# Twelve tiles in the early expert table, first batch loaded part by part, gate logits in column groups

### Which function is being tuned?

```python
x = x + xattn(layernorm(x), ctx, ctx, w_proj, b_proj)     # softmax(q k^T) v, then @ w_proj.T + b_proj
z = layernorm(x)
logits = z @ Wg.T                                          # 8 experts
top_v, top_i = top_k(logits, 2)
gating = softmax(where(chosen, logits, -inf))
x = x + sum_e gating[e] * (silu(z @ W1[e].T) * (z @ W2[e].T)) @ W3[e].T
```

### Which lines change?

- The early table is made after five batches, not six, and holds twelve tiles (`KNOWN`). Six are still done in pieces (`EARLY`), the next six are the first of the loop and no longer need the last table. SyncE's padding stands behind the loads of tile 11.
- The first batch's stack parts are issued one by one as each is ready, ahead of the second batch's loads, and its low keys are made right after its inverse root.
- The logits matmuls hold `wg` (8 columns in 32, the rest zero) and move `z_t`, the four token blocks in four column groups of the array; the result is copied, transposed back (`turn_l`) and copied again.
- The slot offsets of most steps differ by a few slots. Excerpts:

```diff
-EARLY_BATCHES = 6
+KNOWN = 12
+EARLY_BATCHES = 5
-LATER = FFN_TILES - EARLY
+LATER = FFN_TILES - KNOWN
...
-AT_K_PARTS = -6
+AT_K_PARTS = -9
-AT_Q_PARTS = -6
+AT_Q_PARTS = -7
-AT_V_IN = 4
+AT_V_IN = 6
-AT_X_RES = 21
+AT_X_RES = 15
-STEP_TOP = 163
+STEP_TOP = 170
-FIRST, LAST = -27, PER * (B - 1) + 52
+FIRST, LAST = -29, PER * (B - 1) + 52
-AT_EARLY_LOAD = AT_MAX_ROW + PER - 3
+AT_EARLY_LOAD = AT_MAX_ROW + 13
...
             load_weights(0, 0)
+            sp.wait_ge(s_zero, 4)
+            sp.wait_ge(s_kh, 1)
+            k_part(0, 0, 0)
+            k_part(0, 2, 0)
+            sp.wait_ge(s_kl, 1)
+            k_part(0, 1, 1)
+            sp.wait_ge(s_mr, misc_use(0, "turn_q", 0) + 1)
+            q_part(0, 0, 0)
+            q_part(0, 1, 0)
+            sp.wait_ge(s_mr, misc_use(0, "turn_q", 1) + 1)
+            q_part(0, 2, 1)
...
             for _ in early:
                 pass
+            firm_tiles(sp, EARLY, KNOWN, (load_rows, 1), (load_expert, 0))
             sp.wait_ge(s_tab, K_EARLY_TAB + 1)
             for e in range(E):
                 first = sp.value_load(pad_tab[0:1, e:e + 1], min_val=0, max_val=E * REGION)
                 sp.dma_start(z_dram[bass.ds(first, SLOTS), :].rearrange("(s p) c -> p s c", p=P),
                              fill[:, :, :]).then_inc(f_pad, 16)
             total = tiles_in_use(sp)
-            load_expert(EARLY, EARLY // 2, 0, EARLY)
             sp.wait_ge(f_pad, 16 * E)
             sp.wait_ge(s_sc, 128 * B)
             sp.wait_ge(s_x2st, 16 * B)
             sp.wait_ge(s_pad, 32)
-            load_rows(EARLY, EARLY // 2, 0, EARLY)
-            load_expert(EARLY + 1, EARLY // 2, 1, EARLY + 1)
-            load_rows(EARLY + 1, EARLY // 2, 1, EARLY + 1)
-            later_tiles(sp, total, EARLY + 2, (load_rows, 1), (load_expert, 0))
+            firm_tiles(sp, KNOWN, FIRM_TILES, (load_rows, 1), (load_expert, 0))
+            last_tiles(sp, total, (load_rows, 1), (load_expert, 0))
...
                     if name == "logits":
-                        for t in range(NT):
-                            for k in range(2):
-                                mm = nc.tensor.matmul(misc_bank[:, t * E:(t + 1) * E], z_t[:, k, t * P:(t + 1) * P],
-                                                      wg_sb[:, k, :], start=(k == 0), stop=(k == 1))
+                        for k in range(2):
+                            for t in range(NT):
+                                mm = nc.tensor.matmul(misc_bank[32 * t:32 * t + 32, 0:P], wg_sb[:, k, :],
+                                                      z_t[:, k, t * P:(t + 1) * P], start=(k == 0), stop=(k == 1),
+                                                      tile_position=(0, 32 * t))
+                    if name == "turn_l":
+                        mm = nc.tensor.transpose(misc_bank[:, 0:P], logit_t[:, :], ident)
```

More of the change, by code:

```diff
@@ L32 @@
 EARLY = 6
-EARLY_BATCHES = 6
-assert EARLY % 2 == 0 and EARLY <= 2 * T * EARLY_BATCHES // SLOTS - (E - 1)
-LATER = FFN_TILES - EARLY
+KNOWN = 12
+EARLY_BATCHES = 5
+assert EARLY % 2 == 0 and KNOWN % 2 == 0 and EARLY <= KNOWN <= 2 * T * EARLY_BATCHES // SLOTS - (E - 1)
+LATER = FFN_TILES - KNOWN
 REGION = TOKENS + SLOTS
@@ L86 @@
 PER = H
-AT_CHOOSE = 43
+AT_CHOOSE = 44
 AT_CLEAR = -7
 AT_EXP = 8
-AT_K_HI = -20
-AT_K_IN = -26
+AT_K_HI = -19
+AT_K_IN = -25
 AT_K_LO = -9
-AT_K_PARTS = -6
-AT_MAX_ROW = 4
-AT_PICK = 49
-AT_Q_HI = -15
+AT_K_PARTS = -9
+AT_MAX_ROW = 3
+AT_PICK = 51
+AT_Q_HI = -14
 AT_Q_LO = -12
-AT_Q_PARTS = -6
+AT_Q_PARTS = -7
 AT_SCATTER = 51
-AT_V_IN = 4
+AT_V_IN = 6
 AT_WEIGH = 12
[L102 to L108, removed]
-AT_X_RES = 21
[L110 to L117, removed]
-STEP_TOP = 163
-STEP_TOP_INDEX = 164
-HALF_MISC = sorted([(-25, 'turn_q', 0), (-23, 'turn_q', 1), (8, 'max', 0), (18, 'max', 1), (26, 'max', 2), (34, 'max', 3), (36, 'heads', 0), (43, 'heads', 1), (49, 'turn', 0), (53, 'heads', 2), (57, 'heads', 3), (59, 'turn', 1), (61, 'project', 0), (63, 'project', 1), (65, 'project', 2), (67, 'project', 3), (78, 'turn_z', 1), (79, 'turn_z', 0), (80, 'logits', 0), (88, 'prefix', 0)])
-FIRST, LAST = -27, PER * (B - 1) + 52
+AT_W_HI = (1, 7, 12)
+AT_W_LO = (3, 10, 14)
+AT_W_OUT = (2, 7, 14)
+AT_X2_OUT = 40
+AT_X_BIAS = 26
+AT_X_IN = -29
+AT_X_NORM = (-17, -19, -15, -16)
+AT_X_RES = 15
+AT_X_ROOT = -18
+AT_Z_HI = 38
+AT_Z_LO = 44
+AT_Z_NORM = (37, 37, 37, 37)
+AT_Z_ROOT = 38
+STEP_LN2 = (125, 136, 139, 140, 143)
+STEP_PREP = (-98, -95, -85, -80, -80)
+STEP_SLOT = 189
+STEP_TOP = 170
+STEP_TOP_INDEX = 173
+HALF_MISC = sorted([(-23, 'turn_q', 0), (-22, 'turn_q', 1), (8, 'max', 0), (17, 'max', 1), (24, 'max', 2), (33, 'max', 3), (38, 'heads', 0), (43, 'heads', 1), (48, 'heads', 2), (53, 'turn', 0), (58, 'heads', 3), (59, 'turn', 1), (61, 'project', 0), (63, 'project', 1), (67, 'project', 2), (68, 'project', 3), (77, 'turn_z', 0), (79, 'turn_z', 1), (83, 'logits', 0), (84, 'turn_l', 0), (92, 'prefix', 0)])
+FIRST, LAST = -29, PER * (B - 1) + 52
 PIECES = 2 * HC + 1
@@ L205, in whole, with firm_tiles @@
     return step
-def later_tiles(eng, total, first, *steps):
-    with eng.Fori(0, (FIRM_TILES - first) // 2) as i:
+def firm_tiles(eng, first, end, *steps):
+    with eng.Fori(0, (end - first) // 2) as i:
         for par in range(2):
@@ L213, in later_tiles, with last_tiles @@
                 step(i * 2 + (first + par), i + first // 2, par, first + par)
+def last_tiles(eng, total, *steps):
     with eng.Fori(0, (FFN_TILES - FIRM_TILES) // 2) as i:
@@ L274, in build @@
         wp_sb = sb("wp_sb", [P, 2, W])
-        wg_sb = sb("wg_sb", [P, 2, E])
+        wg_sb = sb("wg_sb", [P, 2, 4 * E])
         fill = sb("fill", [P, SUB, ROW])
@@ L305, in build @@
         shift2 = sa("shift2", [P, NT])
+        logit_t = sa("logit_t", [P, P])
         logit = sa("logit", [P, NT, E])
@@ L326, in build @@
         used = sa("used", [P, E])
-        cmp5 = sa("cmp5", [P, LATER, E])
-        cmp6 = sa("cmp6", [P, LATER, E])
+        cmp5 = sa("cmp5", [P, max(LATER, KNOWN), E])
+        cmp6 = sa("cmp6", [P, max(LATER, KNOWN), E])
         expert = sa("expert", [P, FFN_TILES])
@@ L462, in _, with k_part, q_part @@
             sp.dma_start(wg_sb[:, :, :], wg_l).then_inc(s_small, 16)
-            sp.wait_ge(s_zero, 4)
+            def k_part(b, j, part):
+                for par in range(2):
+                    row = 64 * par + j * D
+                    sp.dma_start(k_stack[b % 2][row:row + D, :, :], k16[part][:, par, :]).then_inc(s_kd, 16)
+            def q_part(b, j, part):
+                for par in range(2):
+                    row = 64 * par + j * D
+                    sp.dma_start(q_stack[b % 2][row:row + D, :, :], qt16[part][:, par, :]).then_inc(s_qd, 16)
             def load_weights(e, c):
@@ L519, in load_first_tiles @@
                 load_expert(0, 0, 0, 0)
-                load_expert(1, 0, 1, 1)
             def load_ahead(k, half, par, least):
@@ L542, in _ @@
                 for b in due(slot, AT_K_PARTS):
[L543 to L549, removed]
-                for b in due(slot, AT_Q_PARTS):
[L551 to L557, removed]
+                    if b >= 1:
+                        sp.wait_ge(s_kl, b + 1)
+                        ge(sp, s_b, (b - 1) * UNITS)
+                        for j, part in enumerate((0, 1, 0)):
+                            k_part(b, j, part)
+                for b in due(slot, AT_Q_PARTS):
+                    if b >= 1:
+                        sp.wait_ge(s_mr, misc_use(b, "turn_q", 1) + 1)
+                        ge(sp, s_b, (b - 1) * UNITS)
+                        for j, part in enumerate((0, 0, 1)):
+                            q_part(b, j, part)
                 for b in due(slot, AT_V_IN):
@@ L593, in _ @@
                         load_first_tiles()
+                for b in due(slot, AT_EARLY_LOAD + 4):
+                    if b == B - 1:
+                        load_expert(1, 0, 1, 1)
             for _ in early:
                 pass
+            firm_tiles(sp, EARLY, KNOWN, (load_rows, 1), (load_expert, 0))
             sp.wait_ge(s_tab, K_EARLY_TAB + 1)
@@ L632, in inverse_root, with low_keys @@
                                         ALU.mult).then_inc(done, 1)
+            def low_keys(b):
+                pool.wait_ge(s_kh, b + 1)
+                nc.gpsimd.tensor_tensor(k16[1][:, :, :], kt_in[:, :, :], k16[0][:, :, :],
+                                        ALU.subtract).then_inc(s_kl, 1)
             def choose(b):
@@ L723, in _ @@
                 for b in due(slot, AT_K_LO):
-                    pool.wait_ge(s_kh, b + 1)
-                    nc.gpsimd.tensor_tensor(k16[1][:, :, :], kt_in[:, :, :], k16[0][:, :, :],
-                                            ALU.subtract).then_inc(s_kl, 1)
+                    if b >= 1:
+                        low_keys(b)
                 for b in due(slot, AT_X_ROOT):
@@ L730, in _ @@
                     inverse_root(mv, rstd, shift, s_rstd, b)
+                    if b == 0:
```

(40 more changed lines are left out.)

### Where does the old version spend its time?

How to read it: one execution, slowest core, us unless ns; L and a number is a source line. 1 busy time by engine, 2 the same in 40 slices (tenths; PEclk the granted TensorE clock), 3 DMA queues, 4 the chain that set the end, 5 groups by cost and what they waited for, 6 DMA issues and landing times. The chain is left out here.

```text
span 977.5 us, 20608 instructions
## 1 busy us (share of the span) xinstructions
PE 839.7 (86%) x6800; PEld 521.4 (53%) x6800; DVE 592.1 (61%) x1215; ACT 592.3 (61%) x951; POOL 447.6 (46%) x408
## 2 busy tenths in 40 slices
PE   0478898979789888899878987699999999999995
PEld 0112233323233322333236866599898998898995
DVE  1587887867778687797714554245445554545553
ACT  3368898987888778778683524244444444444442
POOL 4444456766858667685523644122332222233222
PEclk9998999999999999999899989799999999999998
DMA  6774746758476675555172649577543645254641
GB/s 168 191 151 157 179 153 191 146 194 169 155 195 137 219 159 180 120 145 186 60 264 83 216 131 297 161 226 225 154 130 97 178 131 138 43 163 120 198 80 22
DMA packets 66475, 154.28 MB, mean 158 GB/s; under 512 B 7280, under 2 KB 45296, under 8 KB 62576
## 3 DMA queue, kind: packets, MB, share of 16 engines
q1 hardware_dynamic: 52976, 135.63, 47.7%
q0 software_dynamic: 13440, 17.90, 9.4%
HBM read 129.43 MB, written 42.55 MB: 176 GB/s over the span
## 5 line engine op out<-in xcount | busy, mean ns | idle before, releaser
L902 DVE TENSOR_REDUCE neg_max<-ps 128x2 f16<-128x1024 f32 x256 | 307.7, 1220 | 80.0 <-PE ps L1155 78.6
L785 ACT ACTIVATE probs<-ps 128x1024 f32<-128x1024 f32 x256 | 257.5, 1022 | 66.1 <-PE ps L1168 64.2
L699 POOL DMA_INDIRECT out<-y,aim x72 | 112.9, 1568 | 289.1 <-DVE y L1100 240.1
L1270 PE MATMUL ps<-zt,w 128*128 128x256 f16 x792 | 217.1, 274 | 1.1 <-ACT zt L811 1.1
L1272 PE MATMUL ps<-zt,w 128*128 128x256 f16 x792 | 217.1, 274 | 0.0
L1274 PE MATMUL ps<-zt,w 128*128 128x256 f16 x792 | 217.0, 274 | 0.0
L823 ACT ACTIVATE silu<-ps 128x256 f32<-128x256 f32 x216 | 82.4, 382 | 203.2 <-PE ps L1274 196.3
L1082 DVE SCALAR_TENSOR_TENSOR hid<-ps,silu 128x256 f32<-128x256 f32 x216 | 91.7, 425 | 137.0 <-ACT silu L823 133.6
L1155 PE MATMUL ps<-k_stack,q_stack 48*128 48x512 f16 x512 | 106.9, 417 | 58.1 <-ACT probs L785 36.5
L1183 PE MATMUL ps<-probs,v_ext 128*32 128x512 f32 x1024 | 145.4, 641 | 6.1 <-ACT heads L857 5.1
L686 POOL TENSOR_TENSOR w_in<-w_in,scale_w 128x1408 f32<-128x1408 f32 (+1 forms) x24 | 62.6, 2607 | 130.6 <-ACT w_hi L774 130.5
(11 more groups left out here) (122 smaller groups left out, 1124.4 us busy)
## 6 DMA issues: line engine op xcount, KB each, us to landing
w<-w_parts SPq DMA_DIRECT2D x36, 1408.0 KB
w<-w_parts SPq DMA_DIRECT2D x36, 768.0 KB
w_in<-in_w SPq DMA_DIRECT2D x16, 704.0 KB, 5.4
z_in<-slots SPq DMA_DIRECT2D x37, 258.0 KB, 5.3
v_ext<-in_v SPq DMA_DIRECT2D x8, 1024.0 KB, 7.7
k_stack<-k SPq DMA_DIRECT2D x48, 128.0 KB, 4.7
q_stack<-qt SPq DMA_DIRECT2D x48, 128.0 KB, 6.9
w_in<-in_w SPq DMA_DIRECT2D x8, 768.0 KB, 5.2
```

What stands on the lines that cost most here:

```text
L699: nc.gpsimd.indirect_dma_start(out=out, out_offset=bass.IndirectOffsetOnAxis(ap=aim[frm][:, t, 0:1].bitcast(U32), axis=0), in_=y[frm][:, t ...
L785: nc.scalar.activation(probs[g % 2][:, j:j + 2, k, :], pair_banks[PLACE["exp", u] % 3], ACT.Exp, scale=0.25).then_inc(s_exp, 1)
L902: nc.vector.tensor_reduce(neg_max[b % 2][:, i, c:c + 3:2], pair_banks[PLACE["max", u] % 3], AX.X, ALU.max, negate=True).then_inc(s_red, 1)
L1270: nc.tensor.matmul(dst, w[:, kk, 1, cols], z16[:, kk, 0, :], start=(kk == 0), stop=False)
```

### How long did it take before?

| item | value |
|---|---|
| time, median of 3 runs | 984.34 us (981.7 to 991.81) |
| profiled execution: its own time, span | 979.42 us, 977.5 us |
| PE, DVE, ACT, POOL busy | 839.7, 592.1, 592.3, 447.6 us |
| PE busy, granted clock, 0 to 30 us | 2.02 us, 1.00 |
| PE busy, 60 to 480 us | 360.38 of 420 us, 0.96 |
| PE busy, granted clock, 580 to 600 us | 16.96 of 20 us, 0.91 |
| PE busy, granted clock, 600 to 620 us | 10.00 of 20 us, 0.74 |
| PE busy, granted clock, 620 to 640 us | 16.14 of 20 us, 0.91 |
| PE busy, clock, DMA rate, 640 to 660 us | 20.00 of 20 us, 1.00, 268 GB/s |
| PE busy, 660 to 980 us | 307.16 of 320 us, 0.98 |
| starts of two turns of tiles in the loop (L1251) | 656.19, 667.56 us |

### What was predicted before the run?

The matmul engine was taken as the bound in the expert loop, with the change acting where it idles. Sum: 984.3 - 8 (start) - 18 (hand-over) - 4 (clock) + 7 (tile 12, weight loads) = 961, taken as 963 us, range 953 to 975.

### Faster or slower?

Run time went down by 3.5%.

The changed kernel takes 947.36 us, median of six runs (946.58 to 953.08), beside 983.02 us (977.19 to 991.81) for six of the kernel before: ratio 0.965, 95% interval 0.962 to 0.9681. The profiled execution took 953.08 us (span 951.2 us) and is the slowest of the six, so the two traces differ by only 26.3 us; the other 9 us can't be placed in a stage. Part of them may be the clock: the mean granted clock was 0.963 and 0.981 in the two profiled executions, and 0.950 to 0.965 in fourteen further ones of the kernel before and 0.982 to 0.988 in five of the changed kernel.

A forecast was written before the change was run, and what follows sets the result against it.

The forecast's parts named there:

- the logits and the shifted slots I count as zero: Whole kernel: the new form of the gate logits and the moved slot offsets were counted as 0 us.
- a balanced stream: Attention behind the start: taken as balanced, so it should pass on nearly all of the 8 us gained there.
- With six more known tiles none of this stands before tile 6: minus 18 us: Hand-over from pieces to loop: waits of 13.9 us for rows and 4.4 us for hidden values go, minus 18 us.
- 4 us from the clock: Hand-over: granted clock was 0.74 between 600 and 620 us beside the idle time; 4 us put on its coming back.
- the padding's chain: Hand-over: padding, then the rows behind it, 11.19 and 5.26 us, and the next tile's rows, 8.51 us.
- a stall there of 6 us: Before tile 12: padding returns behind tile 11's loads, weights asked for only after the stores landed; new wait of 6 us.
- 18 + 4 - 7: Expert stage: 18 us of waits and 4 us of clock gained, less 6 us before tile 12 and 1 us for weight loads.
- The start, minus 8 us: Start: scores wait 16.45 us for the query stack; parts issued as each is copied should land about 8 us sooner.
- The rival: First loop tiles: stores, weights and rows collide, tiles 6 to 13 wait 3 us each, start lost; 990 us; slower: chance 0.03.

### Why was the prediction wrong?

**The direction was right, the size and the place were not.** Forecast were 963 us in 953 to 975; measured were 947.36 us against 983.02. The main cause of the gain is that the static lists of steps were rearranged, which removed waits of the matmul engine PE in the attention. With the new places of the steps put into the kernel before (and one load of weights four slots later), the time went from 985.97 to 962.17 us, 23.8 of the 35.7 us; undoing them in the changed kernel cost 18.3 us. From the first exponential of one batch to that of the next the attention took 59.0 us and takes 55.4.

**The step that failed: "the logits and the shifted slots I count as zero."** Three terms, each read from one such batch interval, make up the 3.6 us, and a fourth comes in the last batch:

- The offsets. PE idle in an interval fell from 8.6 to 7.1 us (with the offsets alone to 7.0). The forecast took the idle time of the attention for what a balanced stream must have. The waits for exponentials did not become fewer (5.0 us in an interval before, 4.8 with the offsets alone), but the longest of them went from 2.2 to 1.2 us; those for GpSimd's low queries (0.9 us), for the sum with the input (0.7) and for the maxima (0.7) went, and three of 1.5 us in all for copies by ScalarE came.
- The form of the logits. Lines of PE in one interval, before:

```profile
L1226 PE MATMUL ps<-wg_sb,z_t 128*128 128x8 f32 x16 | 1.9, 256 | 0.4 <-ACT z_t L804 0.4
```

and the timeline of the changed kernel:

```profile
273.08 0.64 PE L1260 MATMUL ps<-z_t,wg_sb 128*32 128x128 f32 x16
...
275.37 0.33 PE L1264 MATMUL ps<-con,logit_t 128*128 128x128 f32 x1
```

  That is 1.9 us against 0.97, in every batch. Stretches at the full clock agree: PE busy 49.23 us with the old form and the new offsets, 48.34 with both new. The Trainium skill, "TensorEngine Tiling (Array Packing)", section "When to Use Tiling", names this very step for a small moving side, a swap of the stationary and the streaming operand plus column tiling. The traces agree in kind; the factor here is 1.9 to 0.64, a factor of 3, or 2 with the transpose back.
- The clock. The granted clock fell from the upper of its two levels (2.4 GHz) to the lower (1.2 GHz) for 3.4 us in most batches, 37.4 us in all between the first and the last exponential, and for 13.7 us in the changed kernel, all in one interval. A batch of one and the same kernel with such a fall took 57.6 us and one without 56.2, so it costs 1.4 us. In the third to sixth intervals of the kernel before, of the one with only the new offsets and of the one with all but the new offsets it fell 13 times: six times just behind a wait of PE of 1.9 to 2.2 us for an exponential, which of these only the kernels with the old offsets have, and six times just behind the sixteen logits matmuls in their old form. The changed kernel has neither there, and its clock stayed up. With both new parts and only the start undone, PE once had to wait 2.31 us because a load of weights was late; the clock fell behind it, and that interval took 59.8 us against 55.3 for the same work. The Trainium skill, "TensorE: Matmul & The Clock Gate", section "What's actually happening", says that the gate sets the clock by how busy PE has been recently, and that activity releases the throttle. The falls behind a wait agree with that; behind the old logits PE shows as busy (1.9 us). All this says what came before the falls. No run changed one wait and nothing else.
- The last batch. The early table is 18 dependent small steps on VectorE. Before, it stood ahead of four of the last maxima and the last batch took 54.2 us from first to last exponential; with the new offsets alone it stands behind the last maximum, and the batch took 46.9 us.

**"With six more known tiles none of this stands before tile 6: minus 18 us", and 4 us from the clock.** PE no longer waits for rows at tile 6, and 17.8 us were gained by tile 8. But only about 9 of them are the table's, since the kernel with the old table and all else new had gained 8.7 us at the same tile, with its wait for rows at 14.8 us. The 4.4 us wait for hidden values, part of the 18, was no part of the padding's chain: VectorE was making the last table (576.0 to 582.0 us). It went with the new offsets, with the old table too, and the changed kernel has another of 5.4 us at tile 6, behind the addition of tile 4's results. The 9 us were given back at tiles 12 and 13: the padding, 10.1 us to issue its eight stores and 8.40 until the last landed, holds up first the rows and then the weights (7.15 us) of tile 12, a stall of 8.8 us. The forecast had a stall there of 6 us, for the weights; what PE waited for was the rows, 5.4 us, and a clock that fell with it. So what the table nets in the expert stage is about nothing, where 18 + 4 - 7 = 15 us were counted.

**A cost that the forecast lacked: the table made one batch earlier.** It holds VectorE for 4.7 us while the attention still needs its maxima, and the clock falls; that batch interval took 63.7 us against 53.6 with the table after six batches. Part of the 10.1 us is a fall of the clock 9.3 us ahead of the table, behind a late load of weights. In sum the twelve-tile table brought nothing: with the old table and the new offsets, which put it behind the last maximum, the kernel took 944.36 us.

**The start, minus 8 us.** The scores did come sooner, by 6.6 us, but the attention did not pass nearly all of that on: 2.1 us were left at the first exponential, because the next batch's inputs now come later and VectorE does their statistics ahead of the first maximum. Undoing the start cost 6.7 us by the medians and 2.9 by the ratios to the kernel before, whose 95% intervals overlap; the first exponential came 3.7 us later.

**The rival** feared collisions of stores and weights in tiles 6 to 13 and an end at 990 us. There is one such stall, at tile 12, and more weight traffic (13.4 MB) did no other harm that the waits show: PE waited 0.3 us in all for weights in the changed kernel.

What stays open: single parts undone sum to 29 of the 36 us by the medians (18.3 + 7.1 + 6.7 - 3.0) and to 22 of 34 by the ratios, so 7 to 12 us come only together. The clock is a likely but unproven part of that. The offsets of the preparation alone, set back, cost 18.4 us by the medians (14 by the ratios); which of them matters wasn't tried, nor what the later load of expert 1 is worth.

### What carries over to other kernels?

When a kernel is one long static list on several engines, the order of the small steps is a cost of its own. Look at the idle time of the busiest engine in one repeat of the steady part, not only at the largest wait of the whole kernel, and multiply it by the repeats. Then look at the longest wait within the repeat: here waits of about 2 us were followed by a lower clock, and the same total in shorter waits was not. Moving a wait to a later place gains only what the new place has slack for: follow the moved chain (here stores, then rows and weights) against the deadline of its next user before counting the gain. And bookkeeping that nobody waits for can still be dear if it stands in the list of an engine that feeds the critical one: with the table ahead of the last maxima the last batch took 54.2 us, with it behind them 46.1 to 46.9.

### What did the runs show of the hardware?

In the profiled executions neither new offsets nor new logits by themselves kept the granted clock up in the steady part of the attention, and together they did: over a batch 0.97 in the kernel before, 0.97 with either, 1.00 with both. With both and the start undone it still fell once, to 0.94 over a batch, behind a wait of PE of 2.31 us. The order of the steps and the shape of one group of sixteen small matmuls decided over 1.4 us of 57.6 per batch.

In twelve of thirteen cases the clock fell within 2 us behind a wait of PE of 1.9 to 2.2 us, or behind sixteen matmuls that hold 128 columns and move 8, during which PE shows as busy for 1.9 us.

With the table of six tiles and all else new, the clock did not fall at all between the first and the last exponential of the profiled execution, over 428 us.
